# Selective scan of a conv/attention hybrid: input products moved to TensorE as diagonal products, output products all on GpSimd, scan steps of two short recurrences

**Trace summary.** The page is one execution under the profiler, slowest core; times in us unless marked ns, Lnnn a source line. Parts: engine busy times, 40 slices in busy tenths (PEclk is TensorE's granted clock), DMA queues, the critical chain, the costliest instruction groups (busy, mean ns, idle before and its releaser), DMA issues. The chain is left out here.

```text
span 1587.0 us, 16133 instructions; the slowest of 8 cores (1579.0 to 1587.0 us)
## 1 busy us (share of the span) xinstructions
PE 1238.3 (78%) x4412; PEld 566.5 (36%) x4412; DVE 1320.3 (83%) x1502; ACT 855.8 (54%) x2284; POOL 1033.7 (65%) x698
## 2 busy tenths in 40 slices
PE   6999999979577777777777676767767676699887
PEld 3466555434132333233332223323233322233442
DVE  8588665528699999999999999999999999927557
ACT  0677544553555555555555464655556554445556
POOL 4132233020499999999999999999999999800000
PEclk9999999899689998998999998898988899999888
DMA  6000000001556455544444655464566556110000
GB/s 168 1 2 2 1 2 1 1 20 32 79 139 117 105 109 109 105 102 108 117 105 98 111 105 103 106 114 106 103 114 103 110 95 116 35 31 1 1 0 31
DMA packets 63208, 115.27 MB, mean 73 GB/s; under 512 B 3914, under 2 KB 61578, under 8 KB 62686
## 3 DMA queue, kind: packets, MB, share of 16 engines
q1 hardware_dynamic: 63118, 114.24, 35.7%
HBM read 110.61 MB, written 2.81 MB: 71 GB/s over the span
## 5 line engine op out<-in xcount | busy, mean ns | idle before, releaser
L1048 PE MATMUL PS<-Bb,WP 128*128 128x448 f32 x1344 | 641.9, 627 | 280.9 <-POOL Bb L1136 231.3
L1127 POOL TENSOR_TENSOR Bb<-DU,BR 128x896 f32<-128x896 f32 x336 | 693.3, 2091 | 3.3 <-DMA BR<-bc_rows 3.1
L1048 PEld LDWEIGHTS PS<-Bb,WP 128*128 128x128 f32 x1344 | 276.6, 217 | 643.8 <-POOL Bb L1136 281.9
L1173 DVE TENSOR_TENSOR_SCAN PS<-PS,Bb 128x898 f32<-128x898 f32 x231 | 466.5, 2020 | 6.0 <-ACT PS L1100 3.8
L1100 ACT ACTIVATE PS<-DL,Aneg 128x449 f32<-128x449 f32 x672 | 399.3, 625 | 0.0
L1179 DVE TENSOR_TENSOR Bb<-PS,CR 128x896 f32<-128x896 f32 x231 | 251.5, 1089 | 19.9 <-DVE PS L1173 1.4
L1136 POOL TENSOR_TENSOR Bb<-Bb,CR 128x896 f32<-128x896 f32 x105 | 202.5, 1929 | 42.5 <-ACT hc L1076 31.2
L1173 DVE TENSOR_TENSOR_SCAN Bb<-PS,Bb 128x898 f32<-128x898 f32 x105 | 211.8, 2017 | 0.0
L1076 ACT ACTIVATE hc<-PS 128x2 f32<-128x2 f32 x198 | 33.8, 171 | 296.4 <-DVE Bb L1179 295.9
L1082 ACT ACTIVATE Bb<-hc 128x2 f32<-128x2 f32 x336 | 67.0, 200 | 67.0 <-DVE Bb L1179 58.5
L1115 POOL TENSOR_TENSOR DU<-DL,U 128x448 f32<-128x448 f32 x42 | 43.8, 1043 | 57.7 <-DVE DL L1160 57.7
(11 more groups left out here) (272 smaller groups left out, 1709.5 us busy)
## 6 DMA issues: line engine op xcount, KB each, us to landing
BR<-bc_rows SPq DMA_DIRECT2D x112, 448.0 KB, 7.4
CR<-bc_rows SPq DMA_DIRECT2D x112, 448.0 KB, 5.8
M<-in_masks_dram SPq DMA_DIRECT2D x1, 1715.0 KB, 17.0
WP<-in_packed_dram SPq DMA_DIRECT2D x1, 1562.0 KB, 17.1
XPF<-in_x_dram SPq DMA_DIRECT2D x1, 1176.0 KB, 10.7
xg_save<-XG SPq DMA_DIRECT2D x1, 1176.0 KB, 6.3
XG_again<-xg_save SPq DMA_DIRECT2D x1, 1176.0 KB, 7.3
out_dram<-X SPq DMA_DIRECT2D x3, 336.0 KB, 2.8
```

The source lines that it names most:

```text
L1048: ins = pe.matmul(PS[0:128, Y_BANKS[k], 0:SW], w("ident"), Bb[n % N_BB][:, j, 1:], start=(first and j == 0), stop=(g == NGN - 1 and j == G ...
L1127: pool.tensor_tensor(Bb[n % N_BB][:, :, 1:], DU[:, slot:slot + 1, :].broadcast_to([128, GN, SW]), BR[:, j % N_ROWS, :, :], ALU.mult).then_ ...
L1173: dve.tensor_tensor_scan(b if on_pool(n) else a, a, b, 0.0, ALU.mult, ALU.add).then_inc(scanned, 1)
```

**Old kernel.**

| what | value |
|---|---|
| median of 3 runs | 1605.82 us |
| lowest, highest | 1590.55, 1608.9 us |
| the profiled execution's own time, and the span of its slowest core | 1588.73 us, 1587.0 us |
| busy over the span: PE, DVE, ACT, POOL | 1238.3, 1320.3, 855.8, 1033.7 us |
| weight loads (PEld) | 566.5 us |
| mean granted TensorE clock, the profiled core | 0.911 |
| HBM traffic | 110.61 MB read, 2.81 MB written |

**Computes.**

```python
# layer 1, C = 96 channels, L = 56*56 = 3136 pixels, 4*192 = 768 scan channels, n = 16 states
flat = xc.reshape(b, d, L)
flipped = xc[:, :, ::-1, ::-1].reshape(b, d, L)
xl = jnp.swapaxes(jnp.concatenate([flat, flat, flipped, flipped], axis=1), 1, 2)
A = -jnp.exp(A_log)
x_dbl = xl @ W_x
dt_r = x_dbl[..., :dr]
Bm = x_dbl[..., dr:dr + n]
Cm = x_dbl[..., dr + n:]
delta = jax.nn.softplus(dt_r @ W_delta + b_delta)
def step(h, inps):
    u_t, dt, B_t, C_t = inps
    dA = jnp.exp(dt[:, :, None] * A)
    h = dA * h + (dt * u_t)[:, :, None] * B_t[:, None, :]
    y = jnp.einsum('bdn,bn->bd', h, C_t) + Dv * u_t
    return (h, y)
```

**Modification.** B: the rows of B are no longer multiplied in by GpSimd. ScalarE's queue scatters them, four bytes at a time, into a DRAM array that was zeroed during the first attention, as the diagonals of 56x56 blocks; DMAs load these blocks into the two halves of the partitions. TensorE turns delta·u (56 pixels become the rows) and multiplies it by the stored diagonals, which gives delta·u·B in PSUM for 56 pixels and two states in each matrix product of a 64x64 tile of the array. The last state of the half stretch before is brought in by a small product with an identity.

C: all products with C are GpSimd's, in place in SBUF. The sums over the states are products of 64x64 tiles, crosswise (partitions 0 to 63 into 64 to 127 and the other way round), and the term D·u, once put into the output ahead of the scan by VectorE and ScalarE, is a product with a diagonal in the same sum. The order of the rows in the constants that read the output is changed to suit.

Scan: a step is now one channel tile, half a stretch (224 pixels) and 4 states; there are again 336 steps, each with two recurrences of 452 elements on VectorE, reading decays from SBUF and inputs from PSUM.

```diff
+    diag_dram = nc.dram_tensor("b_diagonals", (NSC, TB, NS, SW), F32, kind="Internal").ap()
...
+                if which == 1:
+                    @block.sync
+                    def _(sp):
+                        sp.wait_ge(zeros_set, 1)
+                        for c in range(NSC):
+                            sp.dma_start(diag_dram[c, :, :, :], zeros[:, :].rearrange("p (o f) -> p o f", o=1)
+                                         .broadcast_to([TB, NS, SW])).then_inc(diag_zeroed, 16)
+                        sp.wait_ge(diag_zeroed, 16 * NSC)
                 @block.gpsimd
                 def _(pool):
+                    if which == 1:
+                        pool.memset(zeros[:, :], 0.0).then_inc(zeros_set, 1)
...
-                        if c >= 2:
-                            dve.wait_ge(act_ev, NCH + 2 + c - 1)
-                            dve.tensor_scalar(px(y, c - 2, 128), px(U[:, 0, :], c - 2, 128), Dsum[:, 0:1], None, ALU.mult)
...
-        SW = 8 * HW
-        NSC = L // SW
-        GN = 2
+                        dve.wait_ge(own["dve"], done - 1 + half_of(c))
+                        dve.wait_ge(mm, 2 * NCH + c + 1)
+                        dve.tensor_tensor(px(y, c, 128), bank(128, c), px(y, c, 128), ALU.add).then_inc(dve_ev, 1)
+        GN = 4
         NGN = NS // GN
         KS = KT // 2
-        N_BB, N_ROWS = 6, 4
+        SPLIT = 2
+        HT = SW // 2
+        SEG = HT + 2
+        BLOCKS = HT // TB
+        N_ROWS = 3
...
         def scan(U, YF):
-            bc_dram = nc.dram_tensor("bc_rows", (2 * NS, L), F32, kind="Internal").ap()
+            c_dram = nc.dram_tensor("c_rows", (NS, L), F32, kind="Internal").ap()
             with ExitStack() as tmp:
-                BR = sbuf(tmp, "BR", [128, N_ROWS, GN, SW])
+                DG = sbuf(tmp, "DGB", [128, N_ROWS, GN, SW])
                 CR = sbuf(tmp, "CR", [128, N_ROWS, GN, SW])
-                Bb = [sbuf(tmp, f"Bb{n}", [128, GN, SW + 1]) for n in range(N_BB)]
-                DL = sbuf(tmp, "DL", [128, 2 * KS, SW + 1])
-                DU = sbuf(tmp, "DU", [128, 2 * KS, SW])
-                T1 = sbuf(tmp, "T1", [128, SW])
-                XD = sbuf(tmp, "XD", [DT_ROWS, L])
-                hc = sbuf(tmp, "hc", [128, KT * NS])
+                H = sbuf(tmp, "H", [128, 2 * KS, GN, SEG])
+                A = sbuf(tmp, "A", [128, 2, KS, GN, SEG])
+                DL = sbuf(tmp, "DL", [128, 2 * KS, SW])
+                DU = sbuf(tmp, "DU", [128, 2, SW + 8])
+                DUT = sbuf(tmp, "DUT", [128, 2 * KS, SW // TB, 64])
+                T1 = sbuf(tmp, "T1", [128, 2, SW])
+                XD = sbuf(tmp, "XD", [64, L])
+                DD = sbuf(tmp, "DD", [128, 2, 64])
+                hc = sbuf(tmp, "hc", [128, 2, NGN, KS, GN])
...
+                GROUP = 2 * KS
+                STEPS = NGN * GROUP
+                ALL = 2 * NSC * STEPS
+                GROUPS = ALL // GROUP
+                LAG = 4
+                Y_BANK = (4, 4, 5)
+                XD_BANK = 6
+                D_BANK = (7, 6, 7)
+                T_BANK = (6, 6, 7)
+                PROJECT_PE, DELTA_PE, TURN_PE = (0, 1, 2, 3), (5, 6, 11), (13, 16, 19)
+                DELTA_DVE, DU_POOL = (8, 9, 15), (8, 9, 15)
+                Y_DVE = (1, 2)
...
+                def base(n, pair):
+                    return 512 * (2 * (n % 2) + pair) + (512 - 2 * SEG if pair == 0 else 0)
+                flat = PS[:, :, :].rearrange("p b f -> p (b f)")
+                def b_pair(n, pair, rows):
+                    return flat[rows, base(n, pair):base(n, pair) + 2 * SEG].rearrange("p (s n) -> p s n", n=SEG)
+                def is_saved(g):
+                    return (g // NGN) % NSC < NSC - 1
+                def saves_up_to(g):
+                    return sum(is_saved(i) for i in range(g + 1))
+                def side(c):
+                    return slice(64 * c, 64 * c + 64)
...
                 @block.sync
                 def _(sp):
                     def store(c):
                         sp.wait_ge(xd_kept, c + 1)
+                        sp.dma_start(c_dram[:, SW * c:SW * (c + 1)], XD[NS:2 * NS, SW * c:SW * (c + 1)]).then_inc(c_stored, 16)
                     store(0)
                     for j in range(GROUPS):
                         z, g = divmod(j, NGN)
                         c, slot = z % NSC, j % N_ROWS
+                        if z + 1 < NSC and g == 3:
                             store(z + 1)
+                        if z < NSC:
+                            if g == 0:
+                                sp.wait_ge(c_stored, 16 * (z + 1))
+                            sp.wait_ge(b_scattered[g], 16 * (z + 1))
+                        old = GROUP * (j - N_ROWS + 1)
+                        at_least(sp, b_up, SPLIT * old)
+                        for r in range(2):
+                            sp.dma_start(DG[64 * r:64 * r + TB, slot, :, :], diag_dram[c, :, GN * g:GN * g + GN, :])\
+                                .then_inc(b_rows[slot], 16)
+                        at_least(sp, c_up, old)
+                        sp.dma_start(CR[:, slot, :, :], c_dram[GN * g:GN * g + GN, SW * c:SW * (c + 1)]
+                                     .rearrange("(o g) n -> o g n", o=1).broadcast_to([128, GN, SW])).then_inc(c_rows[slot], 16)
...
+                    def turn_du(q):
+                        k = q % KS
+                        pe.wait_ge(du_up, q + 1)
+                        if k == 0:
+                            pe.wait_ge(delta_up, q + 2)
+                        if k == 1:
+                            pe.wait_ge(du_kept, q)
+                        for i in range(SW // TB):
+                            for h in range(2):
+                                ins = pe.matmul(PS[side(h), T_BANK[k], 64 * i:64 * i + 64], DU[side(h), q % 2, TB * i:TB * i + 64],
+                                                w("ident", 64 * h, 64 * h + 64)[side(h), :], start=True, stop=True)
+                        ins.then_inc(du_turned, 1)
+                    def carry(n, pair):
+                        z, g, half, k = at(n)
+                        if half == 0 and z % NSC > 0:
+                            pe.wait_ge(saved, saves_up_to(n // GROUP - NGN))
+                        for h in range(2):
+                            last = (H[side(h), k, 2 * pair:2 * pair + 2, SEG - 1] if half else
+                                    hc[side(h), z // NSC, g, k, 2 * pair:2 * pair + 2])
+                            pe.matmul(b_pair(n, pair, side(h))[:, :, 0], w("ident", 64 * h, 64 * h + 64)[side(h), :], last,
+                                      start=True, stop=True)
+                    def times_b(n, pair, i):
+                        z, g, half, k = at(n)
+                        at_t = BLOCKS * half + i
+                        for h in range(2):
+                            r = slice(64 * h, 64 * h + TB)
+                            ins = pe.matmul(b_pair(n, pair, side(h))[:, :, 1 + TB * i:1 + TB * i + TB],
+                                            DUT[r, KS * (z % 2) + k, at_t, :],
+                                            DG[r, n // GROUP % N_ROWS, 2 * pair:2 * pair + 2, TB * at_t:TB * at_t + TB],
+                                            start=True, stop=True)
+                        return ins
+                    def add(m, j):
+                        z, g, half, k = at(m)
+                        first = z >= NSC and g == 0 and half == 0 and j == 0 and k != 1
+                        last = g == NGN - 1 and half == 1 and j == GN - 1 and k > 0
+                        for h in range(2):
+                            ins = pe.matmul(PS[side(1 - h), Y_BANK[k], HT * half:HT * half + HT], w("ident", 64 * h, 64 * h + 64)[side(h), :],
+                                            H[side(h), m % GROUP, j, 1:HT + 1], start=first, stop=last)
+                        return ins
+                    def times_d(z, k):
+                        for h in range(2):
+                            pe.matmul(PS[side(1 - h), Y_BANK[k], 0:SW], DD[side(h), TILE_OF[k], :], pixels(U, z, k)[side(h), :],
+                                      start=True, stop=False)
+                    for i in range(4):
+                        project(0, i)
                     pe.wait_ge(scan_set, 1)
+                    pe.wait_ge(pads_set, 1)
                     for q in range(KS):
                         delta(q)
+                    for q in range(KS):
+                        turn_du(q)
+                    for n in range(ALL + LAG):
+                        z, g, half, k = at(n)
+                        m = n - LAG
+                        if n < ALL:
+                            pe.wait_ge(du_kept, KS * z + k + 1)
+                            slot = n // GROUP % N_ROWS
+                            if n % GROUP == 0:
+                                pe.wait_ge(b_rows[slot], 32 * (n // GROUP // N_ROWS + 1))
+                        if m >= 0:
+                            zm, gm, hm, km = at(m)
```

(175 more changed lines are left out.)

180 lines of the change are left out of this document (45 added, 135 removed).

**After the run.** The kernel now needs 1.4% more time.

The changed kernel takes 1619.84 us (median of 20 runs; the kernel before, 1590.64 us in as many beside them). The ratio is 1.0139 (95% interval 1.0107 to 1.017): about 1.4% slower. This and every later ratio leaves out the slower executions, in which the cores of a die show a lower granted clock, so it is not the quotient of the two medians. The forecast of 1470 us, range 1400 to 1575, missed. The profiled execution took 1601.64 us, with a span of 1599.9 us on its slowest core, against 1588.73 and 1587.0 before.

What follows compares the result with a forecast made beforehand. TensorE was to bound the scan: 336 x 2.4 = 806 us, plus 25 us for the first scatter and longer start, makes 831 instead of 969 us, 138 us less. Predicted 1470 us, range 1400 to 1575.

Steps and rivals of the forecast that it cites:

- the scatter as a cost at the start, with "some" delay later: Scan: 25 us for the first scatter and longer start; later scatters on ScalarE's queue now and then delay decays, unsized.
- the limit at 2.3 to 2.5 us a step: Scan, TensorE: short products carry more overhead for each column, so 2.3 to 2.5 us a step, making TensorE the limit.
- the 2.4 of the sum: Scan, TensorE: the 2.4 us a step that the forecast multiplied by 336 steps to get 806 us.
- the 7.6 us that the same products would take one at a time: Scan, TensorE: a step's 3584 columns, two records each product, without overlap; all four tiles together 1.9 us.
- the attention's rows: Attention, TensorE: 18 records in 0.78 us, 6 in 0.76 us, both under half the serial cost, taken as showing overlap.
- the prediction's rival of tiles that overlap only in pairs: Scan, TensorE: 3.8 us a step, scan 1280 us, about 1910 us in all; no own chance, slower by over 2%: 0.13.
- forecast 1.93: Scan, GpSimd: each C product 1.93 us, 648 us over 336, plus about 45 for delta·u, 2.06 us a step.
- 1.01 to 1.08: Scan, VectorE: a recurrence of 452 elements takes at least 1.01, perhaps 1.08 us; two make 2.02 to 2.16 a step.
- 720 to 765 forecast: Scan, VectorE: recurrences plus 40 us for deltas and outputs, 720 to 765 us in all.
- near 500: Scan, ScalarE: its work stays near 500 us.
- 806 us: Scan: 336 steps at TensorE's 2.4 us; with 25 us for first scatter and longer start, 831 instead of 969 us.

**Why the prediction was wrong.**

**The main cause.** The kernel is slower, and not 8% faster, because the rows of B are scattered value by value: 50,176 writes of four bytes. With the same transfers and bytes written as contiguous runs (which prices the writes but is no way out, as the products with B are then not the reference's) the time was 1476.6 us, 0.9275 of the kernel before, against 1.0139 with the diagonals. That this is almost the 1470 us of the forecast is luck: VectorE's 117 us of waits for TensorE there, which the forecast lacked, about cancel a TensorE step 0.32 us faster than forecast. In the changed kernel the cost shows as ScalarE's queue held for 22.5 to 25.3 us in each of six stretches, and for 26 us ahead of the scan, by four issues that wait for one another to drain; VectorE, whose recurrences need ScalarE's decays, stands for 129 us inside the scan and starts it 26 us later (446.5 us instead of 420.4).

**The step that failed: the scatter as a cost at the start, with "some" delay later.** The prediction gave 25 us for the first scatter and the longer start (measured: 26 us), said that later scatters would now and then delay decays, and gave the other six no number. The others are the same piece of work at the same place in ScalarE's order, so each holds the decays nearly as long: 143.5 us of queue, of which 129 us came through to VectorE. ScalarE's busy time (474 us of 957) had seemed to leave room. But there is one buffer of decays for each tile, so they can be computed at most a group of six steps (12.5 us) ahead, and the program puts the scatters in front of the next group's decays. At the second scatter VectorE ran out 5 us after the hold began. Whether scatters spread over the stretch, or put behind the decays, would have hidden better was not run.

**Taking the hold away is not enough.** Issued from SyncE, the same scatters left the kernel at 0.969 of the kernel before; issued from ScalarE as one scatter of 16 rows, with issues of 0.6 us in place of 25, at 1.001 (interval 0.994 to 1.008). In both VectorE's waits for decays all but vanished and its waits for TensorE rose, from 104 us to 187 and 236 us, 23 of the last ahead of the first recurrence. So about half of the 8.6% that contiguous rows give back goes with ScalarE's hold (1.014 to 0.969), and the rest (0.969 to 0.928) stays with the small writes wherever they are issued. How much of that rest is their traffic and how much the loads held up behind them was not parted. The run with one scatter was forecast at 1470 to 1510 us on the view that the hold was all; spread over all DMA engines, its writes took three times as much of the engines' time, 5.3% instead of 1.8%.

**A term that the sum lacked: TensorE without instructions.** The changed kernel has 23,368 matrix-product records and as many weight loads, where there were 4412 of each, and its instruction queue moved 3.05 MB instead of 0.57. In the changed kernel TensorE stood some 92 us (51.5 + 22.1 + 7.5 + 5.8 + 5.5) ahead of its scan products with nothing that the profile shows to wait for, 74 of them where the program has no wait. With contiguous rows it stood 100 us, with the scatters from SyncE 152, with one scatter of 16 rows 197. In one such stop of 12 us the only block of instructions to arrive came near its end, 23 us after the loads had been issued, with the DMA engines about 90% busy in between. With the loads left out after the third group of steps, besides the contiguous rows, the stops were gone and the time fell by 128 us more, to 1349.0 us. That the stops need the bulk traffic is shown by these runs; that what TensorE lacks is its instructions rests on the places of the stops, in the middle of products without a wait, and on the packets of the instruction queue. No run changed the number of instructions alone. The Trainium skill, Runtime: NRT & Kernel Launch, section Instruction fetch mechanics, says that a sequencer fetches its instructions over a DMA queue in blocks of 16 KiB and that this is mostly hidden. The size agrees (3.05 MB in 186 packets is 16.4 KB each); without the loads it was hidden, and beside them, if the stops are these fetches, it was not, and the measurement decides.

**TensorE's own pace was mis-sized, in the kernel's favour.** The prediction made TensorE the limit at 2.3 to 2.5 us a step, since short products carry more overhead. Where nothing stopped it, a step took 2.08 us (50.0 us for 24), with VectorE 96% and TensorE 100% busy. That is 0.32 us less than the 2.4 of the sum, 107 us over 336 steps, and hid as much of the miss. Which of the two nearly full engines sets the 2.08 us isn't settled. Against the 7.6 us that the same products would take one at a time, the four 64x64 tiles do overlap as the attention's rows had suggested, and the prediction's rival of tiles that overlap only in pairs, 3.8 us a step and 1910 us in all, is refuted.

**Right:** GpSimd at 1.935 us a step for C (forecast 1.93) and 686 us in the stage; VectorE's recurrences at 681/672 = 1.01 us each, the low end of 1.01 to 1.08, and 711 us in all, just under the 720 to 765 forecast; ScalarE at 474 us, near 500.

The ledger of VectorE's 957 us: 14 stretches at the undisturbed 50.0 us are 700; 129 for decays, 104 for TensorE's products and 20 for the outputs' sums make 953. The prediction's sum had 806 us in place of these 957, so the faster step (-107 us) hid part of the three waits (+253 us). Its base was also 15 us high: the kernel before took 1605.8 us in the three runs known then, 1590.6 in the twenty beside the changed kernel.

**What to carry to other kernels.**

When work is moved off a full engine, price the small thing that feeds the new path in every round, not only in the first: a DMA of single values costs by the value (here some 3 ns each: 28 KB took 25 us as four transfers and 20 us as one), and an engine that issued one behind another stood until the earlier had drained. Compare such a hold with how far ahead that engine's results are buffered, not with its idle share. And count instructions: this stage went from 1460 matrix-product records to 20,259, and its program is brought in by DMA like its data. That it then starves beside the loads is the likely reading of TensorE's stops here, and not shown by a run that changes the instructions alone.

**What the runs showed of the hardware.**

- Issuing a scatter of 1792 four-byte values lasted 0.64 us at the least and 6.13 us in the median of the 28; contiguous, 0.34 us. The Trainium skill, DMA: Bandwidth & Descriptors, section Issuing engines are not separate DMA queues, calls the time to initiate a DMA usually small relative to the DMA itself. For the 28 KB store of the rows of C the trace agrees: issued in 0.31 us, it landed after 1.5 us. With scatters behind one another the issue lasted about as long as the draining, 25 us for four.
- A four-byte write took 9.2 ns of a DMA engine's time in the mean when a scatter had 4 rows, and 27 ns when it had 16 (1.8% and 5.3% of the 16 engines' time for the same 50,288 packets).
- After a stop TensorE comes back slow. Three windows around one stop of the changed kernel, before, in and after it: start and end, length, then busy us of PE, PEld (weight loads), DVE, ACT and POOL with the number of instructions, the granted clock as a share of the upper level, the DMA share and GB/s.

```profile
1107.00:1112.00 5.00, 5.00 (x150) 4.67 (x146) 4.38 (x5) 1.24 (x4) 4.23 (x3) 1.00 0.94 177
1112.00:1117.60 5.60, 0.00 (x0) 0.00 (x0) 1.22 (x2) 2.35 (x4) 3.18 (x2) 0.72 0.44 48
1117.70:1122.00 4.30, 4.30 (x84) 4.30 (x88) 2.19 (x2) 0.00 (x0) 0.00 (x0) 0.59 0.01 4
```

  The clock had been at its upper level of the two (2.4 GHz); after 5.6 us without a product it was near the lower (1.2 GHz), and 84 records took 4.3 us where 150 had taken 5.0. So this stop cost more than its own length: VectorE was busy 2.19 us of those 4.3, and 4.38 of the 5.0 ahead of the stop. Over 460 to 660 us, with the holds, the mean granted clock was 0.82; over 1060 to 1260 us, without, 0.97.
